# Expert tiles of 128 rows instead of 256 in a vision tower with a routed layer

## Chip, cores and metric

One NeuronCore of a Trainium2 chip runs the whole program in one launch. The metric is device time in microseconds (us) for one execution, the median of several.

## Reference, cut to what matters

The tower works on 64 images of 49 patches: N = 3136 tokens of width 256. It embeds and norms them, runs a channel attention, then a layer of eight experts, then twelve layers of linear attention and a last block. The change lies in the layer of experts:

```python
h = h + L0_attn(layernorm(h))
x = layernorm(h)
gate_logits = x @ W_gate                      # (tokens, 8)
top_w, top_idx = top_k(gate_logits, 2)        # each token goes to two experts
top_w = softmax(top_w)
for e in range(8):
    y = gelu(x @ W_in[e] + b_in[e]) @ W_out[e] + b_out[e]    # 256 -> 1024 -> 256
    out += combine[..., e] * y                # top_w where e was chosen, else 0
h = h + out
```

Two choices for each of 3136 tokens are 6272 rows of work for the experts. With the reference's inputs its router gives the eight experts 747, 768, 765, 893, 770, 745, 827 and 757 of them.

## The kernel before

**Stages.** The program is a row of blocks with a barrier of all engines between them: `embed_and_norm`, `channel_attention`, `project_and_route`, `experts`, `gather_and_norm`, `linear_attention_layers`, `final_block`. Each matrix product of full precision is made of three with f16 operands (high times high, high times low, low times high), so every operand is split: ScalarE (ACT) copies it to f16, VectorE (DVE) takes the difference. `split_matmuls` (L130) issues the three for each chunk of 128 of the contraction.

**Routing.** `project_and_route` counts the rows of each expert, rounds each count up to whole tiles of `ROWS` (at least `LEAST_TILES` = 2), and so gets each expert's first tile and its number of tiles, kept in `bounds`. Indirect transfers of GpSimd (POOL) put each token's row in its two places of the DRAM buffer `queue`. `channel_attention` has cleared `queue` and the part of `answers` that may stay unwritten.

**Experts.** `experts` runs over the eight experts, and in each over its tiles: first the one at `start`, outside the inner loop, with the flag `ahead`, then `Fori(1, count)`. One tile of index g has these steps.

- SyncE (SP), L1061 and L1072: loads `x_tile` for tile g + 1 from `queue`, then stores `y_tile` of tile g when it is made. There is one `x_tile`. In the tile with `ahead` SP also calls `load_weights(sp, e + 2)` (L959, 2 MB in two transfers) between the two, which waits until the raw weights of expert e + 1 are split.
- TensorE (PE), in this order: `first_layer(0)`, `(1)`, `(2)`, `second_layer(0)`, `first_layer(3)`, `turn(g + 1)`, `second_layer(1)`, `(2)`, `(3)`. `first_layer(q)` is 12 matmuls into `ps_hidden` (two columns of 128 hidden units, six each): weights of the expert are the stationary operand and the tile's `ROWS` tokens the moving one. `second_layer(q)` has 128 tokens of `hidden_pair` as the stationary operand and 256 columns of the output weights as the moving one (L1166): six matmuls for each 128 tokens, and in `second_layer(0)` one more for the bias (L1163). `turn(g + 1)` (L1141) transposes the next `x_tile` and waits for it to land.
- ACT: for each q two Gelu activations of `ROWS` columns from PSUM (L1096), and with `ahead` a quarter of the next expert's weights to f16 (L964, `part_hi`). Then `x_hi_` (L1087) and the move of `ps_y` to `y_tile` (L1104).
- DVE: for each q a cast of `hidden` to `hidden_pair` (L1121) and the difference (L1123), each of 2 x `ROWS` columns, and with `ahead` a quarter of the next expert's low parts (L968, `part_lo`). Then `x_lo` (L1113), which `first_layer(0)` of the next tile waits for.

Of the kernel before, what the change touches and what calls it, by code (L numbers as in the profile page):

```python
# [10 lines left out]
ACT = mybir.ActivationFunctionType  # L11
ALU = mybir.AluOpType
AX = mybir.AxisListType

P = 128
# [7 lines left out]
D = 256  # L23
DC = D // P
# [3 lines left out]
WS = 256.0  # L28
HI, LO = 0, 1
EXPERTS, TOP, HIDDEN = 8, 2, 1024  # L30
MC = HIDDEN // P
ROWS = 2 * P
LEAST_TILES = 2

EXPERT_TILES = (TOP * N + EXPERTS * LEAST_TILES * ROWS) // ROWS
MOST_OF_ONE = -(-N // ROWS)
QUEUE_TILES = EXPERT_TILES + MOST_OF_ONE + 1
SURE_TILES = TOP * N // ROWS
ZERO_ROWS = 4
ZERO_PART = P * ZERO_ROWS  # L40
# [60 lines left out]
def wait_apart(eng, sem, value, passed):  # L101

    eng.wait_ge(sem, value)
    eng.sem_inc(passed, 1)
# [20 lines left out]
def split_matmuls(pe, out, left, right, chunks, first_start=True, check=True):  # L125


    terms = [(c, a, b) for c in range(chunks) for a, b in ((HI, HI), (HI, LO), (LO, HI))]
    for n, (c, a, b) in enumerate(terms):
        mm = pe.matmul(out, left(a, c), right(b, c), start=first_start and n == 0, stop=n == len(terms) - 1,  # L130
                       skip_group_check=not check)
    return mm
# [792 lines left out]
PAIRED = MC // 2  # L925
# [78 lines left out]
def experts(nc, d, keep, c0):  # L1004


    bounds, queue, answers = keep["bounds"], keep["queue"], keep["answers"]
    with ExitStack() as ctx:  # L1008
        def sb(name, shape, dt=F32):
            return ctx.enter_context(nc.sbuf_tensor(name, shape, dt))  # L1010

        def psum(name, shape, dt=F32):
            return ctx.enter_context(nc.psum_tensor(name, shape, dt))

        def sem(name):
            return ctx.enter_context(nc.semaphore(name))

        w_pair, in_b, out_b_rows, ones, ident = c0.w_pair, c0.in_b, c0.out_b_rows, c0.ones, c0.ident
        w_split, load_weights, part_hi, part_lo = c0.w_split, c0.load_weights, c0.part_hi, c0.part_lo
        x_tile = sb("x_tile", [P, 2, D])  # L1020
        xt_pair = sb("x_t_pair", [P, 2, DC, ROWS], F16)
        hidden = sb("hidden", [P, 2, 2, ROWS])
        hidden_pair = sb("hidden_pair", [P, 2, MC, ROWS], F16)
        y_tile = sb("y_tile", [P, 2, D])
        ps_t = psum("ps_x_t", [P, DC, ROWS])
        ps_h = psum("ps_hidden", [P, PAIRED, 2, ROWS])
        ps_y = psum("ps_y", [P, 2, D])

        x_loaded, turned, x_hi, x_split = sem("x_loaded"), sem("e_turned"), sem("x_hi"), sem("x_split")
        hidden_summed, gelu_made, hidden_hi, hidden_split = sem("hidden_summed"), sem("gelu_made"), sem("hidden_hi"), sem("hidden_split")  # L1030
        hidden_used, y_made, y_stored, passed = sem("hidden_used"), sem("y_made"), sem("y_stored"), keep["passed"]
        queue_tiles = queue.rearrange("(g h p) n -> g p h n", h=2, p=P)
        answer_tiles = answers.rearrange("(g h p) n -> g p h n", h=2, p=P)
        block = ctx.enter_context(nc.Block())

        def start_of(eng, e):
# [43 lines left out]
        @block.scalar  # L1080
        def _(act):
            act.sem_inc(gelu_made, PAIRED)
            act.sem_inc(y_made, 1)
            act.sem_inc(y_stored, 16)
            def x_hi_(g):
                act.wait_ge(turned, g + 1)
                act.activation(xt_pair[:, HI, :, :], ps_t[:, :, :], ACT.Copy).then_inc(x_hi, 1)  # L1087

            x_hi_(0)

            def tile(g, e, s, ahead):
                for q in range(PAIRED):
                    act.wait_ge(hidden_split, PAIRED * g + q + 1)
                    wait_apart(act, hidden_summed, PAIRED * g + q + 1, passed)
                    for m in range(2):
                        out = act.activation(hidden[:, q % 2, m, :], ps_h[:, q, m, :], ACT.Gelu, scale=1.0 / WS,  # L1096
                                             bias=in_b[:, bass.ds(e, 1), 2 * q + m:2 * q + m + 1].rearrange("p a b -> p (a b)"))
                    out.then_inc(gelu_made, 1)
                    if ahead:
                        part_hi(act, e + 1, 1 - s, q)  # L1100
                x_hi_(g + 1)
                act.wait_ge(hidden_used, PAIRED * (g + 1) + PAIRED)
                act.wait_ge(y_stored, 16 * g + 16)
                act.activation(y_tile[:, :, :], ps_y[:, :, :], ACT.Copy, scale=1.0 / WS).then_inc(y_made, 1)  # L1104

            all_experts(act, all_tiles(act, tile))

        @block.vector
        def _(dve):
            dve.sem_inc(hidden_split, SLOTS)  # L1110
            def x_lo(g):
                dve.wait_ge(x_hi, g + 1)
                dve.tensor_tensor(xt_pair[:, LO, :, :], ps_t[:, :, :], xt_pair[:, HI, :, :], ALU.subtract).then_inc(x_split, 1)  # L1113

            x_lo(0)

            def tile(g, e, s, ahead):
                for q in range(PAIRED):
                    dve.wait_ge(gelu_made, PAIRED * g + q + 1 + PAIRED)
                    dve.wait_ge(hidden_used, PAIRED * g + q + 1)  # L1120
                    dve.tensor_copy(hidden_pair[:, HI, 2 * q:2 * q + 2, :], hidden[:, q % 2, :, :]).then_inc(hidden_hi, 1)  # L1121
                    dve.wait_ge(hidden_hi, PAIRED * g + q + 1)
                    dve.tensor_tensor(hidden_pair[:, LO, 2 * q:2 * q + 2, :], hidden[:, q % 2, :, :], hidden_pair[:, HI, 2 * q:2 * q + 2, :],  # L1123
                                      ALU.subtract).then_inc(hidden_split, 1)
                    if ahead:
                        part_lo(dve, e + 1, 1 - s, q)
                x_lo(g + 1)

            all_experts(dve, all_tiles(dve, tile))

        @block.tensor
        def _(pe):
            pe.sem_inc(hidden_used, PAIRED)

            def turn(g):
                pe.wait_ge(x_loaded, 16 * g + 16)
                if not isinstance(g, int) or g >= 1:
                    pe.wait_ge(x_split, g)
                for c in range(DC):
                    for h in range(2):  # L1140
                        mm = pe.transpose(ps_t[:, c, h * P:(h + 1) * P], x_tile[:, h, c * P:(c + 1) * P], ident[:, :])  # L1141
                mm.then_inc(turned, 1)

            turn(0)

            def tile(g, e, s, ahead):
                w_in = w_pair[:, s, :, 0, :].rearrange("p a (c m) -> p a c m", c=DC)
                w_out = w_pair[:, s, :, 1, :].rearrange("p a (m c) -> p a m c", m=MC)

                def first_layer(q):  # L1150
                    pe.wait_ge(gelu_made, PAIRED * g + q + 1)
                    for m in range(2):
                        mm = split_matmuls(pe, ps_h[:, q, m, :], lambda a, c: w_in[:, a, c, (2 * q + m) * P:(2 * q + m + 1) * P],
                                           lambda b, c: xt_pair[:, b, c, :], DC, first_start=(m == 0), check=False)
                    mm.then_inc(hidden_summed, 1)

                def second_layer(q):
                    pe.wait_ge(hidden_split, PAIRED * g + q + 1 + SLOTS)
                    if q == 0:
                        pe.wait_ge(y_made, g + 1)  # L1160
                    for h in range(2):
                        if q == 0:
                            pe.matmul(ps_y[:, h, :], ones[:, :], out_b_rows[:, bass.ds(e, 1), :], start=(h == 0), stop=False, skip_group_check=True)  # L1163
                        for m in (2 * q, 2 * q + 1):
                            for a, b in ((HI, HI), (HI, LO), (LO, HI)):
                                mm = pe.matmul(ps_y[:, h, :], hidden_pair[:, a, m, h * P:(h + 1) * P], w_out[:, b, m, :],  # L1166
                                               start=False, stop=(m == MC - 1 and a == LO), skip_group_check=True)
                    mm.then_inc(hidden_used, 1)

                pe.wait_ge(x_split, g + 1)  # L1170
                first_layer(0)
                first_layer(1)
                first_layer(2)
                second_layer(0)
                first_layer(3)
                turn(g + 1)
                second_layer(1)
                second_layer(2)
                second_layer(3)

            body = all_tiles(pe, tile)

            def expert(e, s):
                pe.wait_ge(w_split, PAIRED * e + PAIRED)
                body(e, s)

            all_experts(pe, expert)
# [955 lines left out]
```

## Time and profile before

| what | value |
|---|---|
| time, median of 3 runs | 2180.18 us (2178.96 to 2183.73) |
| the profiled execution's own time | 2182.67 us |
| its span in the trace | 2180.7 us |
| mean granted clock of TensorE | 0.932 of full speed |
| PE, DVE, ACT, POOL busy | 82%, 61%, 53%, 46% of the span |
| stage `experts`, first load issued to last matmul | 537.0 to about 870.5 us |

The span runs from the first to the last instruction that the profiler saw; the execution's own time is 2 us longer. Busy shares are means over stages with different limits, so they don't say what bounds one stage. A matmul's duration in the trace holds its way through the array: matmuls issued back to back overlap, and their rate is read from starts, or from the length of a merged row (start of the first to end of the last).

### The profile page before, as it was taken

To read this page: it belongs to the slowest core of one execution; us is meant where nothing else is said; L and a number is where in the kernel's file an instruction comes from. 1 tells how busy PE (TensorE), PEld (TensorE's weight loads), DVE (VectorE), ACT (ScalarE), POOL (GpSimd) and SP (SyncE) were. 2 spreads that over 40 slices of the span, in tenths; PEclk is the share of its full clock that TensorE was granted. 3 is DMA by queue.
4 is the path that set the end of the run, shared out by engine and by line. 5 is a ranking of instruction groups with operands and counts; after the bars stand their busy time and mean duration, and the time that the engine had idled before them with its cause. 6 is when DMAs were issued, how large, how long until landed. Compare 5 with 4: busy or idle time off the path is not lost. (4 is left out here: it accounts for less than half of the span.)

```text
span 2180.7 us, 71723 instructions
## 1 busy us (share of the span) xinstructions
PE 1782.9 (82%) x29315; PEld 1129.2 (52%) x29316; DVE 1330.5 (61%) x2918; ACT 1155.9 (53%) x2338; POOL 1002.4 (46%) x707
## 2 busy tenths in 40 slices
PE   5557777610989999149999999999999999999967
PEld 4435555410778888025555555555555555555545
DVE  7958787750544554665565555555555555556568
ACT  3337776320544543246666666666666666666444
POOL 4510000145000000647777777777777777777521
PEclk9969999755999999569999999999999999999989
DMA  3251000113222221320000000000000000000001
GB/s 115 82 236 63 0 0 0 45 41 125 102 92 82 82 82 44 112 67 3 26 22 8 27 3 27 3 27 27 3 27 3 27 27 3 27 3 3 3 14 47
DMA packets 41111, 94.30 MB, mean 43 GB/s; under 512 B 5980, under 2 KB 23648, under 8 KB 38818
## 3 DMA queue, kind: packets, MB, share of 16 engines
q1 hardware_dynamic: 35700, 77.45, 10.3%
q0 software_dynamic: 4736, 12.85, 1.9%
q8 instruction: 197, 3.23, 0.6%
q10 hardware_dynamic: 432, 0.39, 0.1%
q14 instruction: 46, 0.38, 0.1%
HBM read 58.76 MB, written 31.92 MB: 42 GB/s over the span
## 5 line engine op out<-in xcount | busy, mean ns | idle before, releaser
L1671 PE MATMUL ps_kv<-layer_w_pair,pair 128*128 128x512 f16 x2304 | 562.0, 380 | 1.7 <-issue 1.7
L1497 POOL TENSOR_TENSOR kv_pair<-kv,kv_pair 128x1024 f16<-128x1024 f32 x192 | 409.8, 2134 | 293.0 <-ACT kv_pair L1538 292.9
L1600 DVE SCALAR_TENSOR_TENSOR kv<-ps_kv,kv_b 128x512 f32<-128x512 f32 x384 | 265.0, 690 | 350.4 <-PE ps_kv L1671 348.9
L1671 PEld LDWEIGHTS ps_kv<-layer_w_pair,pair 128*128 128x128 f16 x2304 | 209.7, 98 | 221.5 <-issue 4.5
L1538 ACT ACTIVATE kv_pair<-kv 128x1024 f16<-128x1024 f32 x192 | 201.1, 1047 | 137.1 <-DVE kv L1600 137.0
L130 PE MATMUL ps_q_or_x<-pair,layer_w_pair 128*128 128x392 f16 x1152 | 213.4, 334 | 7.2 <-PEq L1195 7.2
L1508 POOL TENSOR_TENSOR outer_pair<-outer,outer_pair 128x1024 f16<-128x1024 f32 x96 | 204.5, 2130 | 14.3 <-ACT outer_pair L1568 13.7
L130 PE MATMUL ps_q_or_x<-y_pair,layer_w_pair 128*128 128x392 f16 x1152 | 208.1, 331 | 1.2 <-DVE state L1627 1.2
L1545 ACT ACTIVATE state<-state,proj_b 128x392 f32<-128x392 f32 x176 | 99.8, 614 | 162.1 <-DVE state L1627 162.1
L130 PEld LDWEIGHTS ps_q_or_x<-pair,layer_w_pair 128*128 128x128 f16 x1152 | 105.0, 96 | 110.8 <-issue 30.7
L1627 DVE SCALAR_TENSOR_TENSOR state<-ps_q_or_x,state 128x784 f32<-128x784 f32 x96 | 93.6, 975 | 110.1 <-PE ps_q_or_x L130 110.1
L130 PEld LDWEIGHTS ps_q_or_x<-y_pair,layer_w_pair 128*128 128x128 f16 x1152 | 112.9, 98 | 89.8 <-issue 3.1
L1568 ACT ACTIVATE outer_pair<-outer 128x1024 f16<-128x1024 f32 x96 | 101.5, 1057 | 109.3 <-DVE outer L1619 109.3
L1235 POOL MEMSET ident_f<- 128x128 f32 x1 | 0.2, 205 | 343.1 <-POOLq L1008 343.1
L1166 PE MATMUL ps_y<-expert_w_pair,hidden_pair 128*128 128x256 f16 x1296 | 154.5, 273 | 3.2 <-DVE hidden_pair L1123 3.2
L130 PE MATMUL ps_hidden<-x_t_pair,expert_w_pair 128*128 128x256 f16 x1296 | 152.1, 274 | 4.8 <-DVE x_t_pair L1113 3.8
L1503 POOL TENSOR_TENSOR pair<-state,pair 128x784 f16<-128x784 f32 x88 | 143.4, 1629 | 0.0
L130 PEld LDWEIGHTS ps_hidden<-x_t_pair,expert_w_pair 128*128 128x128 f16 x1296 | 126.5, 99 | 23.9 <-issue 8.7
L1121 DVE CAST hidden_pair<-hidden 128x512 f16<-128x512 f32 x108 | 46.0, 426 | 151.1 <-ACT hidden L1096 150.6
L1166 PEld LDWEIGHTS ps_y<-expert_w_pair,hidden_pair 128*128 128x128 f16 x1296 | 126.2, 98 | 19.3 <-DVE hidden_pair L1123 5.1
L1096 ACT ACTIVATE hidden<-ps_hidden,in_b 128x256 f32<-128x256 f32 x216 | 90.8, 473 | 82.8 <-PE ps_hidden L130 73.5
L1703 PE MATMUL ps_outer<-kv_pair 49*64 49x64 f16 x9216 | 101.0, 194 | 31.4 <-issue 30.9
(255 smaller groups left out, 3168.6 us busy)
## 6 DMA issues: line engine op xcount, KB each, us to landing
queue<-zeros SPq DMA_DIRECT2D x21, 512.0 KB, 5.6
patches<-in_patches_dram SPq DMA_DIRECT2D x25, 384.0 KB, 3.1
layer_w_raw<-in_qkv_w_dram SPq DMA_DIRECT2D x12, 768.0 KB, 4.2
expert_w_raw<-in_in_w_dram SPq DMA_DIRECT2D x8, 1024.0 KB, 4.8
expert_w_raw<-in_out_w_dram SPq DMA_DIRECT2D x8, 1024.0 KB, 7.3
x_tile<-queue SPq DMA_DIRECT2D x28, 256.0 KB, 2.8
answers<-y_tile SPq DMA_DIRECT2D x27, 256.0 KB, 2.2
answers<-zeros SPq DMA_DIRECT2D x8, 512.0 KB, 6.4
```

What stands on the lines that cost most here:

```text
L130: mm = pe.matmul(out, left(a, c), right(b, c), start=first_start and n == 0, stop=n == len(terms) - 1, skip_group_check=not check)
L1166: mm = pe.matmul(ps_y[:, h, :], hidden_pair[:, a, m, h * P:(h + 1) * P], w_out[:, b, m, :], start=False, stop=(m == MC - 1 and a == LO), s ...
L1497: pool.tensor_tensor(kv_pair[:, parity, j, LO], kv[:, j], kv_pair[:, parity, j, HI], ALU.subtract).then_inc(kv_split, 1)
L1503: pool.tensor_tensor(half[LO], images(state[:, :, chunk * CT:(chunk + 1) * CT]), half[HI], ALU.subtract).then_inc(x_split, 1)
L1508: pool.tensor_tensor(flat(outer_pair[:, LO]), flat(outer[:, :]), flat(outer_pair[:, HI]), ALU.subtract).then_inc(outer_split, 1)
L1538: act.activation(kv_pair[:, parity, j, HI], kv[:, j], ACT.Copy).then_inc(kv_hi, 1)
L1545: out = act.activation(x[:, m], x[:, m], ACT.Identity, bias=bias_of(proj_b, l - back, m))
L1568: act.activation(flat(outer_pair[:, HI]), flat(outer[:, :]), ACT.Copy).then_inc(outer_hi, 1)
L1600: dve.scalar_tensor_tensor(kv[:, j, p % BATCH, :], ps_kv[:, p % 2, :], 1.0 / WS, kv_b[:, s, :], ALU.mult, ALU.add).then_inc(kv_copied, 1)
L1627: dve.scalar_tensor_tensor(x, ps_x[:, :, 0:CT], 1.0 / WS, x, ALU.mult, ALU.add).then_inc(x_made, 1)
L1671: mm = pe.matmul(ps_kv[:, p % 2, :], x, w_qkv[:, b, m, D:3 * D], start=(n == 0), stop=(n == len(terms) - 1))
L1703: mm = pe.matmul(ps_o[block_at(r), i, q, m, :], kv_pair[rows, (c - 1) % 2, j, x, jj, k_at:k_at + BLOCK], kv_pair[rows, (c - 1) % 2, j, y, ...
```

## The change

`ROWS` becomes 128 (`PARTS` = 1 part of 128 rows in a tile, where there were two). Each expert's rows are rounded up to 128 instead of 256. The number of tiles in each table grows accordingly: `MOST_OF_ONE` from 13 to 25, `EXPERT_TILES` from 40 to 65. The PSUM tiles keep their size, and their first half is used. The order of the steps on every engine is as it was.

```diff
-ROWS = 2 * P
+PARTS = 1
+ROWS = PARTS * P
...
-QUEUE_TILES = EXPERT_TILES + MOST_OF_ONE + 1
+QUEUE_TILES = -(-(EXPERT_TILES + MOST_OF_ONE + 1) // 4) * 4
...
-        x_tile = sb("x_tile", [P, 2, D])
+        x_tile = sb("x_tile", [P, PARTS, D])
         xt_pair = sb("x_t_pair", [P, 2, DC, ROWS], F16)
         hidden = sb("hidden", [P, 2, 2, ROWS])
         hidden_pair = sb("hidden_pair", [P, 2, MC, ROWS], F16)
-        y_tile = sb("y_tile", [P, 2, D])
-        ps_t = psum("ps_x_t", [P, DC, ROWS])
-        ps_h = psum("ps_hidden", [P, PAIRED, 2, ROWS])
+        y_tile = sb("y_tile", [P, PARTS, D])
+        ps_t = psum("ps_x_t", [P, DC, 2 * P])
+        ps_h = psum("ps_hidden", [P, PAIRED, 2, 2 * P])
         ps_y = psum("ps_y", [P, 2, D])
...
-        queue_tiles = queue.rearrange("(g h p) n -> g p h n", h=2, p=P)
-        answer_tiles = answers.rearrange("(g h p) n -> g p h n", h=2, p=P)
+        queue_tiles = queue.rearrange("(g h p) n -> g p h n", h=PARTS, p=P)
+        answer_tiles = answers.rearrange("(g h p) n -> g p h n", h=PARTS, p=P)
...
-                    for h in range(2):
+                    for h in range(PARTS):
                         mm = pe.transpose(ps_t[:, c, h * P:(h + 1) * P], x_tile[:, h, c * P:(c + 1) * P], ident[:, :])
...
-                        mm = split_matmuls(pe, ps_h[:, q, m, :], lambda a, c: w_in[:, a, c, (2 * q + m) * P:(2 * q + m + 1) * P],
+                        mm = split_matmuls(pe, ps_h[:, q, m, 0:ROWS], lambda a, c: w_in[:, a, c, (2 * q + m) * P:(2 * q + m + 1) * P],
...
-                    for h in range(2):
+                    for h in range(PARTS):
                         if q == 0:
                             pe.matmul(ps_y[:, h, :], ones[:, :], out_b_rows[:, bass.ds(e, 1), :], start=(h == 0), stop=False, skip_group_check=True)
```

The activations and differences of ACT and DVE that read `ps_t`, `ps_h` and `ps_y` take `0:ROWS` or `0:PARTS` of them in the same way.

## Rows read from the trace of the kernel before

**Rows 1.** Busy time by window (engines, TensorE clock, DMA share, GB/s), stage of experts.

```profile
545.00:870.00 325.00, 304.72 (x2738) 266.70 (x2737) 167.57 (x271) 148.82 (x300) 0.00 (x0) 1.00 0.24 81
```

**Rows 2.** Who waited for whom, 545 to 869 us (total us, times, longest).

```profile
PE ps_x_t L1141 <- DMA x_tile<-queue: 9.9, 6, 1.8
```

**Rows 3.** Timeline, PE: first matmuls of tiles (start, us, instruction, idle before).

```profile
542.46 5.78 PE L130 MATMUL ps_hidden<-x_t_pair,expert_w_pair 128*128 128x256 f16 x36 [1.50 <-DVE x_t_pair L1113]
...
657.22 4.10 PE L130 MATMUL ps_hidden<-x_t_pair,expert_w_pair 128*128 128x256 f16 x36
669.55 4.10 PE L130 MATMUL ps_hidden<-x_t_pair,expert_w_pair 128*128 128x256 f16 x36 [0.33 <-DVE x_t_pair L1113]
682.75 4.09 PE L130 MATMUL ps_hidden<-x_t_pair,expert_w_pair 128*128 128x256 f16 x36
693.89 4.09 PE L130 MATMUL ps_hidden<-x_t_pair,expert_w_pair 128*128 128x256 f16 x36
...
859.44 4.09 PE L130 MATMUL ps_hidden<-x_t_pair,expert_w_pair 128*128 128x256 f16 x36
```

**Rows 4.** Timeline, all engines, the last tile (it starts at 859.44).

```profile
859.73 0.60 ACT L1104 ACTIVATE y_tile<-ps_y 128x512 f32<-128x512 f32 x1 [3.05 <-PE ps_y L1166]
860.48 0.40 SPq L1072 DMA_DIRECT2D answers<-y_tile  x1
...
861.03 0.84 ACT L1096 ACTIVATE hidden<-ps_hidden,in_b 128x256 f32<-128x256 f32 x2 [0.71 <-PE ps_hidden L130]
861.40 0.37 SPq L1061 DMA_DIRECT2D x_tile<-queue  x1
861.99 0.43 DVE L1121 CAST hidden_pair<-hidden 128x512 f16<-128x512 f32 x1 [3.92 <-ACT hidden L1096]
...
866.21 0.60 PE L1141 MATMUL ps_x_t<-ident_d,x_tile 128*128 128x128 f32 x4
```

**Rows 5.** Timeline, DVE, a tile with `ahead` (657.22 to 669.55).

```profile
659.93 0.43 DVE L1121 CAST hidden_pair<-hidden 128x512 f16<-128x512 f32 x1 [4.28 <-ACT hidden L1096]
...
662.13 0.42 DVE L1121 CAST hidden_pair<-hidden 128x512 f16<-128x512 f32 x1
...
668.73 0.68 DVE L1113 TENSOR_TENSOR x_t_pair<-ps_x_t,x_t_pair 128x512 f16<-128x512 f32 x1
```

**Rows 6.** Timeline, SP and PE, around the tile after it.

```profile
668.98 0.35 SPq L959 DMA_DIRECT2D expert_w_raw<-in_in_w_dram  x1
...
670.83 0.45 SPq L1061 DMA_DIRECT2D x_tile<-queue  x1
...
678.33 0.66 PE L1141 MATMUL ps_x_t<-ident_d,x_tile 128*128 128x128 f32 x4 [1.84 <-DMA x_tile<-queue]
```

**Rows 7.** Timeline, PE and ACT, channel attention: short shapes.

```profile
249.84 0.77 PE L130 MATMUL ps_attended<-v_pair,exps_t_pair 128*128 128x49 f16 x24
...
257.74 0.58 ACT L452 ACTIVATE v_pair<-ps_v,v_b_scaled 128x98 f16<-128x98 f32 x2
```

**Rows 8.** Groups by line and shape (count, busy us, mean ns, idle before).

```profile
L1166 PEld LDWEIGHTS ps_y<-expert_w_pair,hidden_pair 128*128 128x128 f16 x1296 | 126.2, 98 | 19.3 <-DVE hidden_pair L1123 5.1
...
L1992 DVE TENSOR_TENSOR gated_pair<-ps_gated_t,gated_pair 128x128 f16<-128x128 f32 x25 | 7.1, 283 | 1.1 <-ACT gated_pair L1914 0.6
...
L1374 DVE TENSOR_TENSOR layer_w_pair<-layer_w_raw,layer_w_pair 128x256 f16<-128x256 f32 x8 | 3.3, 425 | 1.1 <-ACT layer_w_raw L1370 1.1
```

**Rows 9.** DMA issues (count, KB each, us from issue to landing).

```profile
x_tile<-queue SPq DMA_DIRECT2D x28, 256.0 KB, 2.8
...
out_dram<-out_tile SPq DMA_DIRECT2D x24, 128.0 KB, 1.7
```

**Rows 10.** Busy time by window around a PE idle stretch, start of `final_block`.

```profile
2094.00:2096.00 2.00, 0.00 (x0) 0.00 (x0) 1.99 (x5) 0.00 (x0) 0.00 (x0) 1.00 0.00 0
...
2100.00:2102.00 2.00, 0.92 (x5) 0.60 (x4) 1.54 (x7) 0.00 (x0) 0.66 (x1) 0.50 0.00 0
```

**Rows 11.** Timeline, PE, the first matmuls after that idle stretch.

```profile
2097.23 1.02 PE L2012 MATMUL ps_x_back<-ident_h,x_with_bias 128*128 128x128 f32 x4 [3.52 <-ACT x_with_bias L1893]
```

More of the change, by code:

```diff
@@ L1086, in x_hi_ @@
                 act.wait_ge(turned, g + 1)
-                act.activation(xt_pair[:, HI, :, :], ps_t[:, :, :], ACT.Copy).then_inc(x_hi, 1)
+                act.activation(xt_pair[:, HI, :, :], ps_t[:, :, 0:ROWS], ACT.Copy).then_inc(x_hi, 1)
             x_hi_(0)
@@ L1095, in tile @@
                     for m in range(2):
-                        out = act.activation(hidden[:, q % 2, m, :], ps_h[:, q, m, :], ACT.Gelu, scale=1.0 / WS,
+                        out = act.activation(hidden[:, q % 2, m, :], ps_h[:, q, m, 0:ROWS], ACT.Gelu, scale=1.0 / WS,
                                              bias=in_b[:, bass.ds(e, 1), 2 * q + m:2 * q + m + 1].rearrange("p a b -> p (a b)"))
@@ L1103, in tile @@
                 act.wait_ge(y_stored, 16 * g + 16)
-                act.activation(y_tile[:, :, :], ps_y[:, :, :], ACT.Copy, scale=1.0 / WS).then_inc(y_made, 1)
+                act.activation(y_tile[:, :, :], ps_y[:, 0:PARTS, :], ACT.Copy, scale=1.0 / WS).then_inc(y_made, 1)
             all_experts(act, all_tiles(act, tile))
@@ L1112, in x_lo @@
                 dve.wait_ge(x_hi, g + 1)
-                dve.tensor_tensor(xt_pair[:, LO, :, :], ps_t[:, :, :], xt_pair[:, HI, :, :], ALU.subtract).then_inc(x_split, 1)
+                dve.tensor_tensor(xt_pair[:, LO, :, :], ps_t[:, :, 0:ROWS], xt_pair[:, HI, :, :], ALU.subtract).then_inc(x_split, 1)
             x_lo(0)
```

## The prediction

> **What bounds the kernel now.** I read the page for the stages, then the windows of the stage that the change touches. In it PE is busy 304.7 of 325 us at full clock, DVE 167.6, ACT 148.8 and POOL not at all [rows 1]: the stage is PE's, and since barriers stand before and after it, what it gains or loses comes out of the whole time.
>
> Next the timeline, for the time of a tile. The weight loads of the second layer number 1296 [rows 8], 48 to a tile, so there are 27 tiles. The first starts its matmuls at 542.46, the last at 859.44 [rows 3]. Three kinds are to be told apart [rows 3]:
>
> - an ordinary tile takes 693.89 - 682.75 = 11.14 us, with no gap on PE. 36 matmuls of 256 columns take 4.09 us including the last one's way of 0.27, so 0.109 us each. 48 + 48 of them, 2 for the bias and 0.44 for the transposes make 11.1.
> - the first tile of an expert (`ahead`, 7 of them) takes 669.55 - 657.22 = 12.33 us. There DVE sets the end: a cast every 2.20 us, four times, then `x_lo` [rows 5].
> - the tile after it (six of them) takes 682.75 - 669.55 = 13.20 us here, 13.02 in the mean. PE waits for `x_tile`, 9.9 us in six waits [rows 2]: its load was issued at 670.83, behind 2 MB of weights issued from 668.98, and the transposes start at 678.33 [rows 6], 9.35 us after the weights.
>
> The sum: 7 x 12.33 + 6 x 13.02 + 14 x 11.13 = 320.2. The stage from the first start to the last tile's end is 859.44 + 11.13 - 542.46 = 328.1. The rest, 7.9 us, lies in the cold first tile, table loads of ACT and the crossings between experts. I keep it as it is.
>
> **The count of tiles.** From the rows of the experts that the reference's inputs give, rounding up to 256 makes 3+3+3+4+4+3+4+3 = 27 tiles, as the trace has, and rounding up to 128 makes 6+6+6+7+7+6+7+6 = 51. Rows computed fall from 6912 to 6528, by 5.6%. That is all that the change can save on PE.
>
> **Matmuls.** A tile of 128 has 48 matmuls with 128 moving columns, 25 with 256 (bias with them), and 2 transposes. 24 matmuls of 49 columns, each with its own load of 128x128, take 0.77 us, 0.0255 each after the last one's 0.18 [rows 7], and 256 columns take 0.109. On the line between, 128 columns take 0.057. So 48 x 0.057 + 25 x 0.109 + 0.22 = 5.7 us of PE a tile, 51 of them 290 us against 27 x 11.1 = 301. The Trainium skill speaks against this price: "TensorE: Matmul & The Clock Gate", section "Back-to-back issue gap", puts a sustained stream of weight loads and matmuls at about 81 ns each at 128 columns. By an estimate with that figure an ordinary tile would be 0.69 us longer than below and the sum 26 us higher; no row here has f16 matmuls of 128 columns, and those of 49 are well below it.
>
> **The chain inside an ordinary tile.** It is what the smaller tile no longer covers. In the last tile [rows 4] the Gelus start 1.59 us after PE's start, 0.28 after the twelfth matmul was issued (1.31). The pair takes 0.84, the cast starts 0.12 later, takes 0.43 with 0.03 to the next, and the difference follows. All of it ends under the 3.9 us of the 36 first matmuls, since ordinary tiles show no gap there [rows 3]. Now with 128:
>
> - the Gelu pair: 0.58 for 98 columns [rows 7], 0.84 for 256 [rows 4]; I take 0.63. The cast of 256 columns: between half of 0.43 and all of it; 0.30. The difference: 0.425 for just this shape [rows 8], with 0.283 for half of it as the low bound.
> - `first_layer(0)` 0.68 + 0.28 + 0.63 + 0.12 + 0.33 + 0.43 + 0.08 for the semaphore = 2.55. PE is through its 36 matmuls at 2.05 and waits 0.5.
> - `second_layer(0)` with the bias to 3.31, `first_layer(3)` to 4.00, `turn` to 4.22, two second layers to 5.53. The last hidden part is ready at 4.00 + 0.28 + 0.63 + 0.12 + 0.33 + 0.43 + 0.08 = 5.87: a second wait, 0.34. The end is at 6.53.
> - the load of x: in the last tile it is issued 1.96 after PE's start [rows 4]. `y_tile` is half as long, so about 1.75. A transfer of 128 KB lands in 1.7 us where it is a store, one of 256 KB in 2.8 [rows 9]; at 2.3 it lands at 4.05 where `turn` wants it at 4.00. Today it lands at 4.8 and is wanted at 6.8. All cover is gone, but up to 0.3 us of lateness falls into the second wait. `x_lo` is ready at about 6.3, in time.
>
> So 6.53 us a tile, 38 of them 248.1. Both sides: with each step at its low bound 5.94 (-22 us over 38), at its high bound 7.2 (+25).
>
> **The first tile of an expert.** `part_lo` and `part_hi` stay as long as they were, over half the matmuls. DVE's 2.20 us falls by what the cast loses, 0.13, and by what a difference loses from 0.68 at 512 columns [rows 5] to 0.425, to some 1.80. The first cast is at 2.71 today [rows 5]; by the shorter matmuls and Gelus at 1.85. Then 1.85 + 4 x 1.80 + `x_lo` 0.41 + 0.14 = 9.6 us, 7 of them 67.2. The late x load of the crossing is covered by this.
>
> **The tile after it.** DVE has split the last weights 0.3 us before this tile starts, and the 2 MB are issued then. The queue is less full by half a store and half a load, 256 KB of 2.5 MB, so x lands about 8.6 after them, not 9.35 [rows 6]: 8.3 us into the tile. `turn` wanted it at 4.0. Then 0.22 + 3 x 0.66 + 0.1 = 2.3: 10.6 us, six of them 63.6. The wait on x grows from 1.65 to 4.3 us each.
>
> **The clock.** Where PE had been idle for 3.52 us [rows 11], the granted clock was still 1.00 in the idle stretch and 0.50 four us on [rows 10]. I expect the same behind each 4.3 us wait: price 1.7 us, as the cold first tile's 36 matmuls took 5.78 us and the warm ones 4.10 [rows 3]. Six times 10.2; from 0 to twice that.
>
> **Around the stage.** First load, transposes, last y and its store are each some tenths shorter, the comparison with 25 limits instead of 13 some tenths longer, less is cleared in DRAM while other work covers it. The last expert's first tile waits 1.0 for x, as the crossing costs SP over a us and nothing covers it. In all about 0.
>
> **The sum.** 67.2 + 63.6 + 248.1 + 7.9 = 386.8, against 328.1: +58.7. With the clock +68.9. The profiled execution would go from 2182.67 to 2251.6; that execution lies 2.5 us above the median of the runs shown, 2180.18, so the median goes to 2249.
>
> **The rivals.**
>
> 1. No loss of clock behind the waits: they last 4.3 us with dense work on both sides, and today's of 1.8 us left the stage at 1.00 [rows 1, 2]. 2180 + 59 = 2239.
> 2. The clock also falls in the first tiles of the experts, where PE is busy 5.7 of 9.6 us. Their chain is DVE's, so only part shows: 7 x 1.7 = 12 more, 2261.
> 3. Weight loads don't hide under short matmuls. A load's record lasts 98 ns [rows 8]. At that pace 36 of them take 3.5 us, `turn` ends at 5.7, and the tile at 8.0: 38 x 1.5 = +57, 2306. Against it speaks the pace of 25 ns with full loads [rows 7]. The figure of the Trainium skill named above would give 2275.
> 4. Faster: PE remains the bound because ACT and DVE finish each short step sooner than I think and x arrives in time also behind the weights, for instance because the engines of the DMA serve the short transfer beside the long ones. Then 51 x 5.7 + 7.9 = 299 and the first tiles' 7 x 3.9 = 27, 326: -2 against 328, and down to -16 if those first tiles lose only half of that: 2164 to 2178. The point from which it decides: with the first tiles and those after them as I have them, the ordinary ones would have to take (328.1 - 67.2 - 63.6 - 7.9) / 38 = 5.0 us, under PE's own 5.7. So x in time behind the weights, six times 4.3, is needed first, and then both waits of the chain gone.
>
> That the change doesn't do what it says would be another number of tiles than 51; the counts are those of the inputs and gave 27 right.
>
> **How the numbers follow.** The forecast 0.62, rival 1 0.17, rival 2 0.08, rival 3 0.07, rival 4 0.06. The likeliest gives 2249. Its own range by the bounds of the steps and clock is 2222 to 2280. It also holds rival 1 and rival 2. Left out are most of rivals 3 and 4 and the ends of the bounds. A measurement of this kernel can tell about 0.2%, 4.4 us, from no change. Faster by that 0.04, within it 0.02, slower 0.94.
>
> **What would show it.** In the profile of the changed kernel: 51 x 24 = 1224 weight loads of `ps_y`; first-layer matmuls 57 ns apart; ordinary tiles at 6.5 us with waits of PE on `hidden_pair` at `second_layer(0)` and `(3)`, together about 0.8; first tiles at 9.6; six waits of PE on the load of `x_tile` of 4.3 us each, 26 in all; the clock at 0.50 behind them; ordinary x loads landing within 0.3 us of when they are wanted. Wrong it would be if the loads of x land much earlier or later than 2.3 us after their issue, since every tile hangs on them now, or if the activations or casts at half the width cost far from what I took.

## The result, and the profile after

The changed kernel takes 2251.6 us (median of 4 runs, 2247.43 to 2252.62) against 2181.95 for the kernel before measured beside it: 1.0317 times as long, 95% interval 1.0298 to 1.0336. The forecast was 2249. The profiled execution has a span of 2250.9 us, before 2180.7. Line numbers after are one higher, so L1166 is L1167.

The stage of the experts, by window (us, then busy time of PE, weight loads, DVE, ACT, POOL, clock, DMA share, GB/s), answers to [rows 1]:

```profile
545.00:935.00 390.00, 315.72 (x3708) 268.15 (x3708) 186.98 (x476) 184.35 (x527) 0.00 (x0) 0.96 0.19 65
```

PE was busy for 94% of its window before, now for 81%: the stage is no longer PE's alone. The first matmuls of tiles answer to [rows 3] (start, length, instruction, idle time before and what ended it):

```profile
540.88 3.53 PE L131 MATMUL ps_hidden<-x_t_pair,expert_w_pair 128*128 128x128 f16 x36 [1.48 <-DVE x_t_pair L1114]
...
591.96 2.18 PE L131 MATMUL ps_hidden<-x_t_pair,expert_w_pair 128*128 128x128 f16 x36 [1.22 <-issue]
...
601.70 2.18 PE L131 MATMUL ps_hidden<-x_t_pair,expert_w_pair 128*128 128x128 f16 x36 [0.72 <-DVE x_t_pair L1114]
...
613.97 2.87 PE L131 MATMUL ps_hidden<-x_t_pair,expert_w_pair 128*128 128x128 f16 x36
...
621.09 2.17 PE L131 MATMUL ps_hidden<-x_t_pair,expert_w_pair 128*128 128x128 f16 x36
...
627.55 2.17 PE L131 MATMUL ps_hidden<-x_t_pair,expert_w_pair 128*128 128x128 f16 x36
...
935.95 2.17 PE L131 MATMUL ps_hidden<-x_t_pair,expert_w_pair 128*128 128x128 f16 x36
```

There are 51 such rows. An ordinary tile takes 627.55 - 621.09 = 6.46 us, the first tile of an expert 601.70 - 591.96 = 9.74, the one after it 613.97 - 601.70 = 12.27. 36 matmuls take 2.17 us, of which the last one's way through the array is 0.22 (the mean length of a row of one such matmul), so (2.17 - 0.22) / 35 = 0.0557 each. From the first start to the end of the last tile the stage takes 935.95 + 6.45 - 540.88 = 401.5 us against 328.1, which is 73.4 more. The first matmul starts 1.6 us earlier than before, and what follows the stage is 1.6 shorter, so the span grew by 70.2.

What PE waited for in the stage (total us, times, longest) answers to [rows 2]:

```profile
PE ps_x_t L1142 <- DMA x_tile<-queue: 22.3, 6, 3.9
PE ps_y L1164 <- DVE hidden_pair L1124: 19.4, 49, 1.8
PE ps_y L1167 <- DVE hidden_pair L1124: 14.2, 16, 1.0
PE ps_hidden L131 <- issue: 9.0, 7, 1.6
```

The first row is the wait on x, 9.9 us before. The second is the first wait of the chain, in nearly every tile. The third lies in the first tiles, where DVE also splits weights. The last, seven waits of up to 1.6 us at the change from one expert to the next ("issue": the profile shows nothing that PE waited for), was not in the prediction. I call that change a crossing.

One ordinary tile, all engines (it starts at 621.09), answers to [rows 4]:

```profile
621.38 0.38 ACT L1105 ACTIVATE y_tile<-ps_y 128x256 f32<-128x256 f32 x1 [1.61 <-PE ps_y L1167]
621.93 0.35 SPq L1073 DMA_DIRECT2D answers<-y_tile  x1
622.05 1.29 ACT L1097 ACTIVATE hidden<-ps_hidden,in_b 128x128 f32<-128x128 f32 x4 [0.28 <-PE ps_hidden L131]
622.79 0.29 DVE L1122 CAST hidden_pair<-hidden 128x256 f16<-128x256 f32 x1 [2.09 <-ACT hidden L1097]
622.81 0.33 SPq L1062 DMA_DIRECT2D x_tile<-queue  x1
...
623.60 0.28 PE L1164 MATMUL ps_y<-out_b_rows,ones_d 128*128 x1 [0.34 <-DVE hidden_pair L1124]
...
625.05 0.39 PE L1142 MATMUL ps_x_t<-ident_d,x_tile 128*128 128x128 f32 x2
...
626.88 0.55 PEld L1167 LDWEIGHTS ps_y<-expert_w_pair,hidden_pair 128*128 128x128 f16 x6 [0.42 <-DVE hidden_pair L1124]
```

The Gelus start 0.96 us in, `second_layer(0)` at 2.51 after a wait, `turn` at 3.96, `second_layer(3)` at 5.79 after another. The prediction had 0.96, 2.55, 4.00 and 5.87.

A first tile (DVE's cycle of 651.16 - 649.37 = 1.79 us, PE waiting for it) and the tile after it, which answer to [rows 5, 6]:

```profile
649.37 0.29 DVE L1122 CAST hidden_pair<-hidden 128x256 f16<-128x256 f32 x1
...
651.16 0.28 DVE L1122 CAST hidden_pair<-hidden 128x256 f16<-128x256 f32 x1
651.49 0.42 DVE L1124 TENSOR_TENSOR hidden_pair<-hidden,hidden_pair 128x256 f16<-128x256 f32 x1
651.83 1.22 DVE L969 SCALAR_TENSOR_TENSOR expert_w_pair<-expert_w_raw,expert_w_pair 128x1024 f16<-128x1024 f32 x1
...
651.97 0.83 PE L1167 MATMUL ps_y<-expert_w_pair,hidden_pair 128*128 128x256 f16 x6 [0.97 <-DVE hidden_pair L1124]
...
653.24 0.33 SPq L960 DMA_DIRECT2D expert_w_raw<-in_in_w_dram  x1
...
654.98 0.35 SPq L1062 DMA_DIRECT2D x_tile<-queue  x1
...
661.58 0.69 PE L1142 MATMUL ps_x_t<-ident_d,x_tile 128*128 128x128 f32 x2 [3.94 <-DMA x_tile<-queue]
```

x lands 661.58 - 653.24 = 8.3 us after the weights were issued. The clock (third number from the right) in the wait of the tile at 552.87 and after it, answers to [rows 10]:

```profile
559.00:560.00 1.00, 0.00 (x0) 0.00 (x0) 0.00 (x0) 0.00 (x0) 0.00 (x0) 1.00 0.92 343
561.00:564.00 3.00, 3.00 (x15) 2.19 (x16) 0.42 (x1) 0.38 (x1) 0.00 (x0) 0.50 0.00 0
```

Full clock in the wait, half of it for the 3 us behind. What that costs is seen on PE's rows behind another of these waits, in the tile at 703.23, beside those of the ordinary tile at 621.09:

```profile
711.07 0.69 PE L1142 MATMUL ps_x_t<-ident_d,x_tile 128*128 128x128 f32 x2 [3.71 <-DMA x_tile<-queue]
711.56 3.52 PE L1167 MATMUL ps_y<-expert_w_pair,hidden_pair 128*128 128x256 f16 x18
...
625.05 0.39 PE L1142 MATMUL ps_x_t<-ident_d,x_tile 128*128 128x128 f32 x2
625.27 2.44 PE L1167 MATMUL ps_y<-expert_w_pair,hidden_pair 128*128 128x256 f16 x18
```

From the transposes to the next tile PE takes 714.92 - 711.07 = 3.85 us, where the ordinary tile takes 2.50, and 0.42 of those are its second wait for DVE. Behind its cold start the stage has eight stretches at half clock. Six follow the waits on x; two begin in first tiles, which have no such wait:

```profile
642.80:646.00 3.20, 3.11 (x30) 2.84 (x27) 0.39 (x2) 2.46 (x4) 0.00 (x0) 0.50 0.15 41
758.90:762.10 3.20, 2.86 (x24) 2.32 (x23) 0.98 (x2) 0.89 (x3) 0.00 (x0) 0.50 0.40 87
```

Transfers of the stage (count, KB each, us to landing) and activation and cast by shape (mean ns in the middle) answer to [rows 8, 9]:

```profile
answers<-y_tile SPq DMA_DIRECT2D x49, 128.0 KB, 1.7
x_tile<-queue SPq DMA_DIRECT2D x49, 128.0 KB, 2.0
```

```profile
L1097 ACT ACTIVATE hidden<-ps_hidden,in_b 128x128 f32<-128x128 f32 x398 | 124.9, 366 | 88.3 <-PE ps_hidden L131 70.3 <-DVE hidden_pair L1124 15.7 <-issue 0.4
...
L1122 DVE CAST hidden_pair<-hidden 128x256 f16<-128x256 f32 x199 | 58.2, 292 | 176.3 <-ACT hidden L1097 176.3
```

### The profile page after: what moved, and what is told of

Same layout as the page of the kernel before. It is cut to its first block and busy times, and to the rows that moved or that the text cites. A ratio compares the mean times of both kernels' runs of the same rounds, so it can differ in the third digit from the quotient of the medians.

```text
span 2250.9 us, 75414 instructions
## 1 busy us (share of the span) xinstructions
PE 1803.4 (80%) x30384; PEld 1138.2 (51%) x30385; DVE 1350.9 (60%) x3134; ACT 1195.8 (53%) x2578; POOL 1003.0 (45%) x707
## 5 line engine op out<-in xcount | busy, mean ns | idle before, releaser
L1167 PE MATMUL ps_y<-expert_w_pair,hidden_pair 128*128 128x256 f16 x1224 | 169.3, 284 | 19.7 <-DVE hidden_pair L1124 14.2
L1097 ACT ACTIVATE hidden<-ps_hidden,in_b 128x128 f32<-128x128 f32 x408 | 128.0, 366 | 90.0 <-PE ps_hidden L131 71.6
L131 PE MATMUL ps_hidden<-x_t_pair,expert_w_pair 128*128 128x128 f16 x2448 | 158.8, 223 | 15.2 <-issue 9.0
L1122 DVE CAST hidden_pair<-hidden 128x256 f16<-128x256 f32 x204 | 59.6, 292 | 183.7 <-ACT hidden L1097 183.7
L131 PEld LDWEIGHTS ps_hidden<-x_t_pair,expert_w_pair 128*128 128x128 f16 x2448 | 149.2, 100 | 22.3 <-issue 19.6
L1167 PEld LDWEIGHTS ps_y<-expert_w_pair,hidden_pair 128*128 128x128 f16 x1224 | 119.8, 102 | 51.9 <-DVE hidden_pair L1124 35.8
```

The source lines that it names most:

```text
L1097: out = act.activation(hidden[:, q % 2, m, :], ps_h[:, q, m, 0:ROWS], ACT.Gelu, scale=1.0 / WS, bias=in_b[:, bass.ds(e, 1), 2 * q + m:2 * ...
```

## The experiments

Each time is a median, beside the kernel before run on the same chip (2181.0 to 2181.3). "Stage" is the time in the profile from the first tile's start to the last tile's end: 328.1 before, 401.5 after. What follows the stage took 1304 to 1310 us in these kernels though no edit touches it, so differences of a few us are read from the stage.

| run | us | ratio to before (95%) | stage |
|---|---|---|---|
| e1, after + x early | 2219.97 | 1.0182 (1.0165 to 1.0199) | 371.5 |
| e2, before + x early | 2171.66 | 0.9958 (0.9941 to 0.9974) | 316.8 |
| e3, after + PE order | 2216.78 | 1.0166 (1.0149 to 1.0183) | 365.5 |
| e4, e1 + weights spread | 2216.09 | 1.0162 (1.0145 to 1.0179) | 362.3 |
| e5, e4 + PE order | 2190.74 | 1.0044 (1.0027 to 1.0061) | 337.4 |
| e6, before + x early + weights spread | 2161.00 | 0.9909 (0.9892 to 0.9925) | 308.1 |
| e7, after, counts rounded to 256 | 2273.64 | 1.0427 (1.0410 to 1.0444) | 423.1 |
| e8, after, PE's crossing | 2248.64 | 1.0319 (1.0301 to 1.0336) | 399.0 |
| e9, e5 + store ahead of weights | 2183.49 | 1.0013 (1.0003 to 1.0024) | 333.1 |

**e1: the wait on x.**

```diff
             load_x(0)
             load_weights(sp, 1)
+            sp.wait_ge(turned, 1)
+            load_x(1)
             def tile(g, e, s, ahead):
-                sp.wait_ge(turned, g + 1)
-                load_x(g + 1)
+                sp.wait_ge(turned, g + 2)
+                load_x(g + 2)
```

> The kernel after, with each load of x_tile issued as soon as the tile before it is transposed, half a tile earlier and ahead of the weights in SP's queue. Theory: the six waits on x (22.3 us in the profile of the kernel after) come from the order in the queue and bring the half clock behind them. Both go: six tiles fall from 71.3 to 6 x 6.46 = 38.8, and 1.5 us from the tiles behind them, so about -34 us, 2218, and the clock stays at 1.00. Rival A: the clock falls because PE is busy only some 85% of the time, not because of these waits: -22 only, 2230, and the clock at 0.50 in places as before. Rival B: the loads are slow because the DMA engines are busy with the weights, whatever the order: no wait goes, 2252.

Measured 2220.0, 31.6 less. No wait of PE on x is left behind the first load, so they came from the load's place behind the weights, and rival B falls. The edit moves the load ahead of the weights (592.55 against 597.28 for the second expert), so it doesn't tell whether the order in the queue or the sharing of the DMA engines made it late. The second and third tiles of six experts take 81.8 us in place of 111.6: 22.3 of the 29.8 are the waits. The other 7.5 are not the clock's price but what is left of it net of three things that came new: PE's wait of 0.42 us for DVE at `second_layer(3)`, which the wait on x had covered, is back in six tiles, the clock is at half behind two first tiles (0.6 us each), and ACT waits for a store in four experts' third tiles (0.6 to 0.9 us each). First PE around the end of a first tile, with the window over it (mean clock 0.66), then ACT's wait in the stage:

```profile
596.04 1.17 PE L1171 MATMUL ps_y<-expert_w_pair,hidden_pair 128*128 128x256 f16 x6 [0.97 <-DVE hidden_pair L1128]
597.59 3.22 PE L131 MATMUL ps_hidden<-x_t_pair,expert_w_pair 128*128 128x128 f16 x36 [0.38 <-DVE x_t_pair L1118]
```

```profile
595.00:600.00 5.00, 3.66 (x32) 3.01 (x32) 2.50 (x6) 1.14 (x4) 0.00 (x0) 0.66 0.26 77
```

```profile
ACT y_tile L1109 <- DMA answers<-y_tile: 14.0, 6, 2.7
```

Here 36 matmuls take 3.22 us instead of 2.17 though no x wait stands ahead of them, only a first tile with its three waits of 0.97 us on DVE: the clock fell there too, as rival 2 of the prediction has it, behind two of the seven first tiles of experts. Elsewhere in the stage it stays at 1.00, so rival A falls in the main. And ACT waits for the store of y, which is now the one behind the weights.

**e2: the same on the kernel before.**

> The same edit on the kernel before. Theory: its six waits on x (9.9 us in all) go, six tiles fall from 13.0 to about 11.2: -10 to -11 us, 2171. Rival B: no change, 2182.

Measured 2171.7 and a stage 11.3 us shorter. The wait could be removed there too, and it was less than half as large (9.9 us against 22.3).

**e3: the chain.**

```diff
                 first_layer(0)
                 first_layer(1)
                 first_layer(2)
-                second_layer(0)
                 first_layer(3)
-                turn(g + 1)
+                second_layer(0)
                 second_layer(1)
+                turn(g + 1)
                 second_layer(2)
                 second_layer(3)
```

> The kernel after, with PE's order changed alone: the fourth first layer ahead of the first second layer, and the transposes of x after the second second layer. Theory: an ordinary tile takes 6.46 us because the chain over ACT and DVE is longer than PE's work ahead of it, at two places. With the new order both are covered: 48 x 0.056 + 25 x 0.109 + 0.22 = 5.65 us of PE bound the tile, 38 of them -30 us, and the 1.0 to 1.6 us that PE loses at each crossing between experts shrink, since more matmuls are queued behind the last wait: another -5. 2217. Rival A: ACT and DVE set the pace, each tile stays at 6.3 to 6.5: 2247 to 2252. Rival B: the crossings stay as they are: 2222.

Measured 2216.8. One ordinary tile on PE (start, length):

```profile
808.72 2.84 PE L131 MATMUL ps_hidden<-x_t_pair,expert_w_pair 128*128 128x128 f16 x48
811.40 0.27 PE L1164 MATMUL ps_y<-out_b_rows,ones_d 128*128 x1
...
812.82 0.38 PE L1142 MATMUL ps_x_t<-ident_d,x_tile 128*128 128x128 f32 x2
...
814.34 2.84 PE L131 MATMUL ps_hidden<-x_t_pair,expert_w_pair 128*128 128x128 f16 x48
```

5.62 us and no gap: PE's own work, so the other 0.84 of the 6.46 were the two waits. Rival A falls. The crossings stayed (tiles of 6.5 to 7.3 us instead of 5.63, 9.0 us in all), as rival B had it. That the time came out at the theory's 2217 all the same is in part luck: the tiles after first tiles fell by 8.7 us in sum, where six times 0.84 is 5.0.

**e4: the first tiles.** On e1, two quarters of the next expert's weights in each of the first two tiles.

```diff
-                tile(start, e, s, not (isinstance(e, int) and e == EXPERTS - 1))
-                with eng.Fori(1, count) as i:
+                more = not (isinstance(e, int) and e == EXPERTS - 1)
+                tile(start, e, s, (0, 1) if more else ())
+                tile(eng.snap(start + 1, ...), e, s, (2, 3) if more else ())
+                with eng.Fori(2, count) as i:
...
-                    if ahead:
-                        part_lo(dve, e + 1, 1 - s, q)
+                    if q < 2 and ahead:
+                        part_lo(dve, e + 1, 1 - s, ahead[q])
```

> e1 and on top of it the splitting of the next expert's weights spread over the first two tiles of an expert, two quarters in each, in place of four in the first. Theory: the first tile is DVE's by 4 x 1.8 us; with two quarters DVE's chain gives 7.5 us a tile, two tiles 15.0 instead of 9.74 + 6.46 = 16.2: -8 us against e1, 2210. Rival: what DVE has to do stays the same in sum, and the two tiles together take the same 16.2: 2218.

```profile
586.04 2.18 PE L131 MATMUL ps_hidden<-x_t_pair,expert_w_pair 128*128 128x128 f16 x36 [1.23 <-issue]
...
593.77 2.17 PE L131 MATMUL ps_hidden<-x_t_pair,expert_w_pair 128*128 128x128 f16 x36
...
601.40 2.17 PE L131 MATMUL ps_hidden<-x_t_pair,expert_w_pair 128*128 128x128 f16 x36
```

The pair takes 7.73 + 7.63 = 15.4 us in the trace instead of 16.2 or more, and the stage is 9.2 shorter, with the clock at 1.00 behind every first tile; the time fell by 3.9 only, since what follows the stage took 5.3 more in this run's profile. By the stage it is the theory, by the time alone it would be open.

**e5 and e9: all of it in tiles of 128.** e5 is e4 with e3's order. e9 moves SP's store of y ahead of `load_weights` in addition.

> The kernel after with the three edits together: x loads half a tile earlier, weights spread over two tiles, PE's order. Theory: the savings lie in different tiles and add up: 37 ordinary tiles at 5.63, 7 pairs of first tiles at 2 x 7.4, crossings 7 x 1.3, cold start and table loads 5: about 326 us from the first to the last tile, 402 in the kernel after and 328 in the kernel before, so 2176, level with the kernel before (2181) at the edge of what can be told. Rival: the y stores behind the weights, or DVE's chain, take back what the order gives in the tiles behind the first: 2190.

> e5 with SP's store of y ahead of the load of the weights. Theory: e5 fell short by 11 us mostly because in six tiles ACT waited for the store of y behind 2 MB of weights (15.3 us in six waits), which showed as tiles of 6.6 to 7.2 us behind the pair in place of 5.63, some 8 us in all. With the store ahead those tiles take 5.63: -7 to -8 us, 2183, level with the kernel before. Rival: the weights now start 2.5 us later, and the x load behind them is late instead: 2190.

e5 gave 2190.7, the rival's number. Its reason is seen in the fourth tile of an expert in e5:

```profile
606.15 2.84 PE L131 MATMUL ps_hidden<-x_t_pair,expert_w_pair 128*128 128x128 f16 x48
608.21 0.38 ACT L1111 ACTIVATE y_tile<-ps_y 128x256 f32<-128x256 f32 x1 [2.91 <-DMA answers<-y_tile]
...
610.21 0.28 PE L1170 MATMUL ps_y<-out_b_rows,ones_d 128*128 x1 [1.22 <-DVE hidden_pair L1130]
```

ACT can't empty `ps_y` until the store before it has landed behind the weights; the Gelus stand behind that on ACT, and PE waits 1.22 us for them. e9 removed that wait and gave 2183.5, which is 0.13% above the kernel before (0.03 to 0.24%). So the stores were about half of e5's 15 us over its theory; the pairs of first tiles, 15.4 us and not 14.8, are some 4 more. Three small waits on x, 1.2 us in all, came for it.

**e6: the same two edits in tiles of 256.**

> The kernel before (tiles of 256) with x loads half a tile earlier and the weights spread over two tiles. Theory: each first tile gives back the 1.2 us by which DVE outlasts PE, -8 us against the 2171.7 of the x loads alone: 2163, the fastest of all, because in 256 rows everything but PE is covered. Rival: DVE's late x_lo costs the same in two halves: 2171.

Measured 2161.0, 0.9% faster than the kernel before and the fastest of all. First tiles without a table load take 11.2 us, as good as an ordinary one:

```profile
648.22 4.10 PE L130 MATMUL ps_hidden<-x_t_pair,expert_w_pair 128*128 128x256 f16 x36
...
659.42 4.09 PE L130 MATMUL ps_hidden<-x_t_pair,expert_w_pair 128*128 128x256 f16 x36
```

**e7: the two halves of the change apart.** Each count of tiles is that of 256 rows, doubled.

```diff
-            pool.iota(limits_i[:, :], [[ROWS, MOST_OF_ONE]], ...)
+            pool.iota(limits_i[:, :], [[2 * ROWS, MOST_OF_ONE]], ...)
...
-            then(dve.tensor_scalar(tiles_f[:, :], tiles_f[:, :], float(LEAST_TILES), None, ALU.max))
+            then(dve.tensor_scalar(tiles_f[:, :], tiles_f[:, :], LEAST_TILES / 2.0, 2.0, ALU.max, ALU.mult))
```

> The kernel after, tiles of 128 rows, but each expert's rows rounded up to 256 as before, so 54 tiles instead of 51. It tells the two halves of the change apart. Theory: each tile added costs its 6.46 us, three of them 19.4: 2271. So the smaller rounding alone is worth -19 and the smaller tile +89. Rival: a tile of padding costs less than a full one or none of it, because part of the time hangs on the experts (first tiles, waits on x), not on the tiles: below 2262.

Measured 2273.6, 22 us above the changed kernel, for three tiles more; three ordinary ones are 19.4, and the first tiles and those after them took 2.1 more. So the finer rounding is worth some -22 us, and the smaller tile costs 2273.6 - 2181.2 = +92.

**e8: the crossings.**

```diff
-            def expert(e, s):
-                pe.wait_ge(w_split, PAIRED * e + PAIRED)
-                body(e, s)
-            all_experts(pe, expert)
+            start, count = start_of(pe, 0), tiles_of(pe, 0)
+            for e in range(EXPERTS):
+                pe.wait_ge(w_split, PAIRED * e + PAIRED)
+                tile(start, e, e % 2, False)
+                after_it = (start_of(pe, e + 1), tiles_of(pe, e + 1)) if e + 1 < EXPERTS else None
+                with pe.Fori(1, count) as i:
+                    tile(pe.snap(start + i, ...), e, e % 2, False)
+                if after_it:
+                    start, count = after_it
```

> The kernel after, with PE's instructions for the eight experts written out one after the other, and the two table values that say where the next expert's tiles begin and how many there are loaded behind the first tile of the expert before instead of at the crossing. Theory: PE loses 1.0 to 1.8 us at each of 7 crossings because its sequencer loads these values only after the last wait of a tile, with six matmuls (0.66 us) queued; with the loads moved most goes: -7 us, 2244, and the crossing tiles at 6.5 to 7.0. Rival: what costs is leaving one loop and entering the next (branches, registers), not the loads: crossing tiles stay at 7.5 to 7.9, 2250.

Measured 2248.6, which can't be told from 2251.6, and a stage 2.5 us shorter. The trace tells more. The tiles ahead of a crossing fell from 7.5 to 8.3 us to 6.46 (PE's waits on issue are gone, 10.2 us in seven), as the theory had it, but its 7 us did not come: the seven first tiles rose by 8.1, those without a table load on ACT from 9.74 to 10.69:

```profile
688.70 2.17 PE L131 MATMUL ps_hidden<-x_t_pair,expert_w_pair 128*128 128x128 f16 x36
...
690.63 0.63 ACT L1097 ACTIVATE hidden<-ps_hidden,in_b 128x128 f32<-128x128 f32 x2 [1.26 <-PE ps_hidden L131]
...
692.20 0.28 PE L1164 MATMUL ps_y<-out_b_rows,ones_d 128*128 128x256 f16 x1 [1.33 <-DVE hidden_pair L1124]
```

PE starts the new expert in time, but the first Gelu comes 1.93 us in, not 0.96: ACT has a crossing of its own, as it loads the same two values and changes its loop. The row names PE as what it waited for, but PE's twelve matmuls were done some 1.0 us earlier and ACT's last activation too. What is left are ACT's own instructions; that is argued, as no run moved them. That PE's wait goes where this work is moved away was shown; whether the loads of the two values or the loop itself, e8 doesn't tell, as it changed both.

## Why the prediction was right

The time lies 2.6 us from the forecast and most of the mechanism is the one forecast, but one place, the crossings, was missed, and other terms off the other way cancel part of it. By the prediction's own steps:

| term | forecast | measured |
|---|---|---|
| tiles | 51 | 51 |
| matmul of 128 columns | 0.057 us | 0.0557 |
| ordinary tile x 38 | 6.53, 248.1 | 6.46, 245.5 |
| first tiles x 7, with cold start and table loads | 67.2 + 5.8 | 73.1 |
| tiles after them x 6, with the clock | 63.6 + 10.2 | 71.3 |
| crossings, and the rest of the stage | 2.1 | 11.6 |
| stage | 397.0 | 401.5 |

(5.8 is the share of the kept 7.9 that lay in the first tiles of the kernel before: their seven took 92.2 us in place of 7 x 12.33. The other 2.1 lay at crossings. Of the 11.6, 10.2 are crossings and 1.5 is half clock that reached into three of the tiles behind those after first tiles.)

**The tile count and the matmuls** were right. The Trainium skill's figure of 81 ns for a stream at 128 columns ("TensorE: Matmul & The Clock Gate", section "Back-to-back issue gap") doesn't hold here: of the 2448 first-layer matmuls, each with its own weight load, those at full clock ran at 55.7 ns. The same section's formula for one gap alone, columns by 2.4 plus 2.5 ns, gives 55.8, and the trace agrees. With it rival 3 falls.

**The chain** was right at both places, shown by e3, which covers the waits and gets PE's 5.62 us. The activation pair took 0.63, the cast 0.29.

**The first tiles**: DVE's cycle is 1.8 us as forecast. Together with the cold start and the table loads they came out at the sum.

**The wait on x** was right in place, cause and nearly in size: 22.3 us in six, not 26, because x landed 8.3 us after the weights were issued and not 8.6. e1 removes it.

**The clock** fell behind all six of these waits as forecast, and the price, 10.2, was somewhat low. From the transposes to the next tile the six tiles take 23.6 us (3.4 to 4.3 each), where the ordinary tile without its wait takes 2.50 - 0.42 = 2.08: 11.1 more, and another 1.5 in the tiles behind. Waits are not all of it, as the two stretches at half clock in first tiles show, the place of rival 2. They cost little: the first tile at 642.27 takes 11.24 us, the one at 749.02, which like it has a table load, 11.00; and where the second reached into the next tile (`first_layer` in 3.20 us instead of 2.18 at 760.01), that tile's wait on x was shorter, 3.25 us in place of some 3.8. Rival 2's further 12 us did not come.

**The step that failed** is "the rest, 7.9 us, lies in the cold first tile, table loads of ACT and the crossings between experts. I keep it as it is." The seven tiles ahead of a crossing take 55.4 us, 10.2 over seven ordinary ones, where crossings cost 1.9 to 2.1 before. In the trace 2.06 us pass between the weight load that ends PE's last wait (691.43) and the first of the next expert (693.49), and only six matmuls of 0.109 are queued for them. In e3 it is the same: DVE is done at 679.71, six matmuls are left, and the next expert's first weight load comes at 681.78; so the order that took the waits away left the crossings. In a tile of 256 rows twelve matmuls stand behind that wait, and the wait itself was over before PE came to it: in the last tile of the kernel before DVE was done at 868.6, and PE issued its last matmul at 870.5, 1.9 us of cover. This cover, too, was lost with the smaller tile, and I had named it for the waits only. What in a crossing takes the 2 us stays open (e8).

**Around the stage** I had 0, it was -3.2, and the wait of 1.0 for x in the last expert's first tile did not come (6.46 us), as x lands in 2.0 and not 2.3. Nor did the profiled execution lie 2.5 above the median, as before, but 1.0. These and the crossings are of opposite sign, so that 2249 lies so near to 2251.6 is in part luck.

**Rival 4** put the point of decision at x in time and both waits gone. e5 and e9 are that kernel and more (first tiles spread too): they take 2190.7 and 2183.5, not the 2164 to 2178 of that rival. With the crossings and the pairs of first tiles left, PE is not the bound everywhere even there. And e6 shows that tiles of 256 profit from the same repairs.

## What to carry to other kernels

A smaller tile saves padding in proportion, but every latency that the large tile hid is paid once for each tile. Before halving one, write the chain over the other engines beside PE's work ahead of each wait, the age of each load at the point where it is wanted, and what stands behind a large transfer in its queue; and count what an engine's sequencer must do where loops meet, against the work queued behind its last wait. Where padding was 5.6% of 300 us, two repairs of such waits in the large tile (20 us, e6) gave about as much as the whole rounding did.

## What was not expected of the hardware

PE lost 1.0 to 1.8 us at each change of loop, though nothing in the data made it wait; with PE's part moved away, ACT showed the same (its first Gelu 0.97 us later, e8). A load of 128 KB landed in 2.0 us where one of 256 KB took 2.8. The granted clock fell to 0.50 at the end of a first tile in which PE's longest idle stretch was 0.97 us, with one of 1.25 just ahead of it (e1, 587.8 to 596). Behind the tile at 677.69 of the same run, with the same waits, it stayed at 1.00, and so it did in the ordinary tiles with waits of 0.34 and 0.42 us.
